# Expert weights loaded during the attention before, low parts moved to VectorE, other slots for rows and queries, and the second attention pass issued ahead of the first

### What is the reference?

```python
x = x + attn_a0(layernorm(x), Wqkv, b_qkv, Wout, b_out)   # 16 heads of 16, ALiBi bias, causal mask
x = x + ffn0(layernorm(x), W_q, keys, down_embed, up_embed, gate_w, up_w, down_w)   # expert block
x = x + attn_b0(layernorm(x))                             # attention over features
x = x + ffn0(layernorm(x), ...)                           # expert block again, same weights
x = x + attn_a1(layernorm(x), W_q, W_k, W_v, W_o)         # 16 heads, 4 key heads, rotary, no mask
x = x + ffn1(...); x = x + scan(...); x = x + ffn1(...)   # the tail

# attention a: p = softmax(q @ k.T / 4 + bias, masked); ctx = p @ v; return ctx @ Wout.T + b_out
# ffn0:
queries = (h @ W_q).reshape(2, n, 64)
routing = einsum('tnd,tdk->tnk', queries, keys)           # top 8 of 64 on two sides, top 8 of the pairs
ew = silu(h . down_embed[indices]) * softmax(scores)
return silu(h @ gate_w) * (h @ up_w) @ down_w + sum(ew * up_embed[indices])
```

### What was edited?

The raw wq, and the left halves of gate and up, get tensors of their own (the memory later holds the queries and the products h) and are loaded in the masked attention. VectorE subtracts the low parts of these three, GpSimd those of the other six, the last five of them between its chunk work. ScalarE's copies are placed anew, and two counters replace one. Queries and router scores come two and three chunks after the transposes of the rows, instead of one and two; the transposes move from chunk 5 to chunk 4, except in the first batch row of the first block. GpSimd's normalisation of a coming row moves after chunk 3 in the first batch row of the first block. In both attentions `scores2` with its masks is issued ahead of `scores1` with its masks.

```diff
@@ -250,15 +250,15 @@
                     key, halves, at = parts[k]
                     raw[k] = Scope(nc, name, short).sb(f"raw{k}", halves.high[at].shape)
 
-        N_H, N_WTS = 4, 7
+        N_EARLY, N_H, N_WTS = 3, 4, 7
         for k in range(N_WTS, len(parts)):
             raw[k] = xn[:, k - N_WTS, :, :].rearrange("p t d -> p (t d)").rearrange("p (c f) -> p c f", c=parts[k][1].high.shape[1])
         sg = s.sb("silu", [P, 2, T])
-        q_row = s.sb("qT", [P, T])
+        q_row, h = g["expert_q"], g["expert_h"]
         qT = [q_row, sg[:, 1, :], q_row, q_row]
         if parts:
-            place_raw(range(N_H))
-        h = s.sb("h", [P, RING, T])
+            raw.update(g["expert_raw"])
+            place_raw(range(N_EARLY, N_H))
         hc = Halves(s.sb("h_high", [P, RING, T], F32R), s.sb("h_low", [P, RING, T], F32R))
         sx, sy = s.sb("sx", [P, U, NKEYS]), s.sb("sy", [P, U, NKEYS])
         tx, ty, ts = s.sb("tx", [P, U, K8]), s.sb("ty", [P, U, K8]), s.sb("ts", [P, U, K8])
@@ -289,9 +289,18 @@
         q_ready, qt_ready, r_ready, r_free = s.sem("q_ready"), s.sem("qt_ready"), s.sem("r_ready"), s.sem("r_free")
         LO, HI = slice(0, LOWKEYS), slice(LOWKEYS, LOWKEYS + NKEYS)
         PR = slice(LOWKEYS + NKEYS, LOWKEYS + NKEYS + K8 * K8)
-        CUTS_BEFORE_ROWS, CUTS_BEFORE_CHUNKS = 0, 6
+        ROWS_AT = [5 if parts else 4, 4]
+        CUTS = {0: (4,), 1: (5,), 2: (6, 7), 3: (8,)} if parts else {}
+        LOWS = {0: (4, 5), 1: (6,), 2: (7,), 3: (8,)} if parts else {}
         part_in = [s.sem(f"part{k}_in") for k in range(len(parts))]
-        w_high, w_low = s.sem("w_high"), s.sem("w_low")
+        w_high, w_first, w_later = s.sem("w_high"), s.sem("w_first"), s.sem("w_later")
+
+        def wait_split(eng, n):
+
+            if parts:
+                eng.wait_ge(w_first, min(n, N_EARLY))
+                at_least(eng, w_later, n - N_EARLY)
+
         block = stack.enter_context(nc.Block())
 
         @block.sync
@@ -299,7 +308,8 @@
             for k, (key, halves, at) in enumerate(parts):
                 if k == N_WTS:
                     sp.wait_ge(transposed, 2)
-                sp.dma_start(raw[k][:], sources[key][at]).then_inc(part_in[k], 16)
+                if k >= N_EARLY:
+                    sp.dma_start(raw[k][:], sources[key][at]).then_inc(part_in[k], 16)
             for dst, src, sem in load_later:
                 sp.dma_start(dst, src).then_inc(sem, 16)
 
@@ -309,7 +319,7 @@
 
                 found = [k for k, part in enumerate(parts) if part[0] == key]
                 if found:
-                    pe.wait_ge(w_low, found[-1 if after else 0] + 1)
+                    wait_split(pe, found[-1 if after else 0] + 1)
 
             def rows(k):
                 pe.wait_ge(xn_ready, k + 1)
@@ -396,11 +406,11 @@
                         down(b, j - LAG)
                     elif b > 0:
                         down(b - 1, NCH - LAG + j)
-                    if b < 2 and j == 5:
+                    if b < 2 and j == ROWS_AT[b]:
                         rows(2 + b)
-                    if b < 2 and j == 6:
+                    if b < 2 and j == ROWS_AT[b] + 2:
                         queries(2 + b)
-                    if b < 2 and j == 7:
+                    if b < 2 and j == ROWS_AT[b] + 3:
                         router(2 + b)
             for j in range(NCH - LAG, NCH):
                 down(B - 1, j)
@@ -410,7 +420,10 @@
             def cut(k):
                 if k < len(parts):
                     key, halves, at = parts[k]
-                    act.wait_ge(part_in[k], 16)
+                    if k < N_EARLY:
+                        act.wait_ge(g["arrived"]["experts"], g["loads"]["experts"])
+                    else:
+                        act.wait_ge(part_in[k], 16)
                     act.activation(halves.high[at], raw[k][:], ACT.Copy).then_inc(w_high, 1)
 
             def high_row(k):
@@ -431,16 +444,17 @@
                 at_least(act, down_done, n - RING + 1)
                 act.activation(hc.high[:, n % RING, :], h[:, n % RING, :], ACT.Copy).then_inc(high_done, 1)
 
-            for k in range(CUTS_BEFORE_ROWS):
-                cut(k)
+            cut(0)
             for k in range(2):
                 high_row(k)
-            for k in range(CUTS_BEFORE_ROWS, CUTS_BEFORE_CHUNKS):
+            for k in range(1, N_EARLY):
                 cut(k)
             for k in range(2):
                 copy_queries(k)
             for k in range(2):
                 copy_scores(k)
+            cut(N_EARLY)
+            wait_split(act, N_H)
             for b in range(B):
                 for j in range(NCH):
                     n = NCH * b + j
@@ -452,13 +466,14 @@
                     if j == (4 if b == 0 else 0):
                         act.wait_ge(arg_ready, b + 1)
                         act.activation(ex[:, :, :], arg[:, :, :], ACT.Exp).then_inc(exp_done, 1)
-                    if b == 0 and j < 3:
-                        cut(CUTS_BEFORE_CHUNKS + j)
-                    if b < 2 and j == 6:
+                    if b == 0:
+                        for k in CUTS.get(j, ()):
+                            cut(k)
+                    if b < 2 and j == ROWS_AT[b] + 1:
                         high_row(2 + b)
-                    if b < 2 and j == 7:
+                    if b < 2 and j == ROWS_AT[b] + 3:
                         copy_queries(2 + b)
-                    if b < 2 and j == 8:
+                    if b < 2 and j == ROWS_AT[b] + 4:
                         copy_scores(2 + b)
             high_part(CHUNKS - 1)
 
@@ -471,18 +486,25 @@
                                               ALU.add, ALU.mult)
                 last.then_inc(xn_ready, 1)
 
-            for k, (key, halves, at) in enumerate(parts):
+            def low_part(k):
+                key, halves, at = parts[k]
                 pool.wait_ge(w_high, k + 1)
-                pool.tensor_tensor(halves.low[at], raw[k][:], halves.high[at], ALU.subtract).then_inc(w_low, 1)
+                pool.tensor_tensor(halves.low[at], raw[k][:], halves.high[at], ALU.subtract).then_inc(w_later, 1)
+
+            if parts:
+                low_part(N_EARLY)
             for b in range(B):
                 for j in range(NCH):
                     n = NCH * b + j
                     pool.wait_ge(high_done, n + 1)
                     pool.tensor_tensor(hc.low[:, j % RING, :], h[:, j % RING, :], hc.high[:, j % RING, :],
                                        ALU.subtract).then_inc(low_done, 1)
-                    if b < 2 and j == 1:
+                    if b == 0:
+                        for k in LOWS.get(j, ()):
+                            low_part(k)
+                    if b < 2 and j == (3 if b == 0 and parts else 1):
                         pool.wait_ge(stats_ready, 1)
-                        at_least(pool, w_low, len(parts))
+                        wait_split(pool, len(parts))
                         pool.wait_ge(transposed, 1 + b)
                         normalise(2 + b)
 
@@ -614,30 +636,38 @@
                 elif part <= len(following):
                     norm_apply(dve, x, following[part - 1], nb_next, xn[:, part - 1, :, :], NT * (part - 1))
 
+            def low_part(k):
+                key, halves, at = parts[k]
+                dve.wait_ge(w_high, k + 1)
+                dve.tensor_tensor(halves.low[at], raw[k][:], halves.high[at], ALU.subtract).then_inc(w_first, 1)
+
             dve.sem_inc(xn_ready, 2)
+            if parts:
+                low_part(0)
             for k in range(2):
                 take(k)
+            if parts:
+                for k in range(1, N_EARLY):
+                    low_part(k)
             cn = Chain(dve, norm_steps, NormBuffers.steps(2 * NT))
             cn.start(0)
             tile_stats(dve, cn, x, [NT * ROWS[k] + t for k in (2, 3) for t in range(NT)], nb)
             dve.tensor_scalar(minus[:, :], nb.mv[:, :, 0], -1.0, None, ALU.mult).then_inc(stats_ready, 1)
-            if parts:
-                dve.wait_ge(w_low, N_H)
             for b in range(B):
                 if b > 0:
                     c.resume(b)
                 for j in range(NCH):
                     product(b, j)
                     if parts and b == 0 and j == FC - 2:
-                        dve.wait_ge(w_low, N_WTS)
+                        wait_split(dve, N_WTS)
                     if b > 0 and j == LAG:
                         add_to_x(b - 1)
+                    if b < 2 and j == ROWS_AT[b] + 1:
+                        take(2 + b)
                     if b == 0 and j < FC:
                         route(0, j)
                     if b > 0 and j < FC - EC:
                         route(b, EC + j)
-                    if b < 2 and j == 6:
-                        take(2 + b)
                     if b + 1 < B and j >= FC:
                         route(b + 1, j - FC)
                     if b == B - 1 and 5 <= j < 8:
@@ -1033,14 +1063,14 @@
```

(30 more changed lines are left out.)

### Where does the old version spend its time?

The page is one execution under the profiler, slowest core; times in us unless marked ns, Lnnn a source line. Parts: engine busy times, 40 slices in busy tenths (PEclk is TensorE's granted clock), DMA queues, the critical chain, the costliest instruction groups (busy, mean ns, idle before and its releaser), DMA issues. The chain is left out here.

```text
span 1573.7 us, 20720 instructions
## 1 busy us (share of the span) xinstructions
PE 1372.8 (87%) x7632; PEld 963.7 (61%) x7632; DVE 1074.9 (68%) x2164; ACT 623.5 (40%) x1159; POOL 341.3 (22%) x305
## 2 busy tenths in 40 slices
PE   3799899768999988999958799999789889889897
PEld 2455454357888877888843334333277668677676
DVE  5665655487687667867758566677366578888765
ACT  1254544443343233333313465666532334333221
POOL 2411100063433303433324140300021001021010
PEclk9799999989999999999977999999989899999899
DMA  5836240040000000000041431400000000000000
GB/s 129 95 46 82 28 57 2 1 156 1 1 1 1 1 1 1 1 1 1 1 76 22 84 61 27 52 2 2 1 1 0 1 1 1 1 0 1 15 14 27
DMA packets 32174, 39.05 MB, mean 25 GB/s; under 512 B 5986, under 2 KB 27210, under 8 KB 31946
## 3 DMA queue, kind: packets, MB, share of 16 engines
q1 hardware_dynamic: 32074, 37.73, 14.1%
HBM read 14.45 MB, written 2.10 MB: 11 GB/s over the span
## 5 line engine op out<-in xcount | busy, mean ns | idle before, releaser
L1314 DVE TENSOR_REDUCE attn_negm<-ps 128x2 f32<-128x1024 f32 (+3 forms) x256 | 255.9, 1021 | 89.9 <-PE ps L928 46.9
L1139 ACT ACTIVATE attn_probs<-ps 128x512 f32<-128x512 f32 (+3 forms) x512 | 237.1, 515 | 178.3 <-PE ps L956 99.5
L481 POOL TENSOR_TENSOR moe_h_low<-moe_h,moe_h_high 128x512 fp32r<-128x512 f32 x96 | 138.2, 1442 | 271.4 <-ACT moe_h_high L432 271.4
L948 PE MATMUL ps<-attn_qs,attn_ks 99*128 99x512 bf16 (+4 forms) x512 | 153.2, 347 | 31.2 <-ACT attn_probs L1139 19.1
L928 PE MATMUL ps<-attn_ks,attn_qs 96*128 96x512 bf16 (+4 forms) x512 | 142.1, 362 | 32.9 <-DMA attn_ks<-attn_part 22.3
L449 ACT ACTIVATE moe_silu<-ps 128x512 f32<-128x512 f32 x96 | 57.5, 599 | 234.2 <-PE ps L355 234.1
L1751 PE MATMUL ps<-sb_f_down,tail_h 128*128 128x256 f32 x512 | 123.5, 387 | 7.2 <-DVEq L2042 7.2
L948 PEld LDWEIGHTS ps<-attn_qs,attn_ks 102*128 102x128 bf16 (+1 forms) x512 | 49.1, 97 | 126.8 <-ACT attn_probs L1139 100.4
L969 PE MATMUL ps<-attn_probs,attn_va 128*32 128x512 f32 (+3 forms) x1024 | 117.7, 533 | 0.0
L1751 PEld LDWEIGHTS ps<-sb_f_down,tail_h 128*128 128x128 f32 x512 | 98.6, 194 | 24.3 <-DVEq L2042 7.3
L2015 DVE TENSOR_TENSOR tail_h<-tail_silu,ps 128x512 f32<-128x512 f32 x64 | 43.6, 682 | 84.7 <-PE ps L1741 54.1
(11 more groups left out here) (336 smaller groups left out, 3238.8 us busy)
## 6 DMA issues: line engine op xcount, KB each, us to landing
attn_qs<-attn_part SPq DMA_DIRECT2D x96, 128.0 KB, 4.7
attn_ks<-attn_part SPq DMA_DIRECT2D x48, 128.0 KB, 7.2
out_x<-x SPq DMA_DIRECT2D x4, 512.0 KB, 2.6
x<-in_x SPq DMA_DIRECT2D x1, 1536.0 KB, 13.4
attn_ks<-attn_part SPq DMA_DIRECT2D x24, 64.0 KB, 4.8
moe_raw<-in_f_gate SPq DMA_DIRECT2D x2, 512.0 KB, 6.7
moe_raw<-in_f_up SPq DMA_DIRECT2D x2, 512.0 KB, 7.9
moe_raw<-in_f_down SPq DMA_DIRECT2D x2, 512.0 KB, 8.7
```

Source lines behind the costliest of these rows:

```text
L481: pool.tensor_tensor(hc.low[:, j % RING, :], h[:, j % RING, :], hc.high[:, j % RING, :], ALU.subtract).then_inc(low_done, 1)
L948: last = pe.matmul(ps[:, SC + k, 0:width2(kt)], ks[0:ROWS2, b % 2, hd % KH, kt * P:(kt + 1) * P], qs[0:ROWS2, b % 2, hd, T - width2(kt):T] ...
L1139: act.activation(pr[:, s2 % RING, j, 0:n], ps[:, SC + k, 0:n], ACT.Exp, scale=HD ** -0.5).then_inc(exp_done, 1)
L1314: dve.tensor_reduce(m, ps[:, 2 * half:2 * half + 2, 0:width1(qt)], AX, ALU.max, negate=True).then_inc(r1_free, 1)
```

### What were the times without the change?

| what | value |
|---|---|
| profiled execution | 1575.52 us, span 1573.7 us |
| TensorE busy | 1372.8 us (87%) |
| VectorE busy | 1074.9 us (68%) |
| ScalarE busy | 623.5 us (40%) |
| GpSimd busy | 341.3 us (22%) |
| 60 to 306 us (masked attention, steps): TensorE / VectorE / ScalarE busy | 220.04 / 145.76 / 122.07 us |
| 310 to 350 us (start of the first expert block) | 25.02 / 30.92 / 17.89 us, GpSimd 22.52 us |
| 905 to 1150 us (unmasked attention, steps) | 222.30 / 151.88 / 145.05 us |

### Faster or slower?

Faster: a run takes 1.1% less time than it did.

The changed kernel takes 1560.84 us, median of four runs (1556.62 to 1561.20), against 1575.96 us for the kernel before: a ratio of 0.9894, with a 95% interval of 0.9867 to 0.9921. That is 15.1 us, less than half of the 34 us forecast.

The account below looks back on a forecast made before the run. TensorE, 87% busy, was taken to bound the kernel almost everywhere, the change winning back only its waits. 9 + 13 + 5 + 7 = 34 us off 1575.6 gave 1542 us, range 1522 to 1564.

Parts of the forecast that it names:

- The unmasked attention (forecast 13 us faster): Unmasked attention: ScalarE's 62 us of waiting for scores shrinks, 0.2 us for each of 64 steps, 13 us in all.
- the slack of 0.4 us that the forecast saw: Unmasked attention: a step takes about 3.4 us with under 3 us of TensorE work; 0.2 us of gain counted.
- The masked attention (forecast 9 us): Masked attention: first-pass masks, about 0.2 us, leave the loop and exponentials start earlier; 0.15 us for 64 steps, 9 us.
- The expert blocks (forecast 5 and 7 us): Expert blocks: 5 us from first chunks starting earlier, 7 us from waits before the queries going away.
- the slots: Expert blocks: the 5.51 us wait for low rows before the queries goes, with smaller ones in other rounds; 7 us.
- the early start: First expert block: queries copied by about 321, chunks starting near 325 instead of 332.30; counted as 5 us.
- That part of it would return: First expert block: ScalarE's wait for GpSimd's low part and rows waiting at chunk 5 return part, leaving 5 us.
- the forecast 350: First expert block: GpSimd finishes a normalisation only near 350 us, so the rows at chunk 5 may wait.

### Why was the prediction wrong?

The direction was right and the size was not: 34 us were forecast, the time fell by 15.1 us, from 1575.96 to 1560.84 us. One term of the sum carries the miss.

**The unmasked attention (forecast 13 us faster): wrong, and the main cause.** In each step of an attention TensorE makes two pairs of first-pass scores (for the row maxima), two pairs of second-pass scores (for ScalarE's exponentials) and one context product. The step of the prediction that failed said that a step of 3.4 us with under 3 us of TensorE work must get 0.2 us shorter when the second pass's scores, and so the exponentials, start earlier. A plain step, one with no other job in it, took 3.38 us before and 3.38 us after. The step is a loop through second-pass scores, exponentials, second-pass scores and context product, and it held one pair of first-pass scores in either order: ahead of the loop's first scores before, behind its last scores after. An earlier start within a step, with the same work between two such starts, gains nothing. With both pairs of first-pass scores put into the wait for the exponentials, the plain step fell to 2.95 us, 55 steps from 245.1 to 231.4 us, and the kernel from 1560.8 to 1546.8 us, which shows both the loop and what it had left. So the slack of 0.4 us that the forecast saw was real; it was the wrong edit to reach it.

**The order cost the unmasked attention almost nothing, too.** From its first context product to its 56th the stage took 244.3 us before and 245.1 after; with its old order put back alone it took 245.0. Some steps with other jobs did get longer. One shows how: ScalarE's copy of the context (0.60 us) used to run while first-pass scores were made. Now second-pass scores come at once, the copy delays the exponentials, TensorE waited 0.24 us at the next pair, and the step took 3.52 us (912.57 to 916.09 us) where it had taken 3.38 (934.56 to 937.94 us). Other steps got shorter by as much. From its first scores to its end the whole stage took 4.4 us more than before. With the old order put back alone 2.1 us of that were still there, most of them (1.3 us) ahead of the first context product, and their cause is open. Another 1.6 us came behind the last context product, where eight output matmuls took 3.57 us instead of 1.97 at a lower granted clock (0.88 against 1.00). That leaves 0.7 us for the order.

**The masked attention (forecast 9 us): right mechanism, somewhat too large.** The first pass's masks did lie in the loop of every step, and moving them behind the exponentials' start took them out. 55 steps fell from 210.6 us to 203.5, that is 7.1 us or 0.13 us a step, where 0.15 had been counted. In the two profiles compared the stage ended 8.3 us earlier: behind those 55 steps another 1.8 us were won, of which about 0.5 came from the order and the rest with a granted clock of 1.00 against 0.92, and 0.6 us were lost at the start. With both attentions back in the old order the kernel took 1562.7 us, only 1.9 us more than the changed kernel, although these steps took their 7 us more; in the profile 3.7 of them were hidden by a start that happened to be that much quicker.

**The expert blocks (forecast 5 and 7 us): near in sum, by some luck in the split.** The first chunk started 9.5 us earlier within its block (8.2 us in, against 17.7), where about 7 had been forecast, and the stage gained 8.5 us. The second block gained 5.0. With the old slots for rows and queries put back alone the blocks took 4.9 and 5.1 us more and the kernel 1568.7 us, so the slots are worth about 10 us, more than the 7 forecast. What is left for the early start is 3.6 us, less than the 5 forecast. That part of it would return was right: TensorE stood 8.0 us before the transposes of the third rows, behind GpSimd's normalisation, which ended at 345.8 us, near the forecast 350. But that wait was not the price by itself: with the rows moved two chunks later it vanished, TensorE waited 6.2 and 4.2 us for VectorE instead, and the block took 222.3 us against 220.2.

**Left out of the sum:** a signal of VectorE that had stood behind three fills at the start of the unmasked attention now stands ahead of them. The way from the second block's last addition to the attention's transposes fell from 5.7 to 3.4 us. The fills took about 1.2 us of it; the other 1.1 us were not traced to a cause.

### What carries over to other kernels?

Before a reordering is priced, walk the loop once around: list what lies between one start of an operation and its next start, along the waits, and price only what the new order takes out of that list. Moving a piece of work from one side of a loop to the other changed nothing; putting it into a wait inside the loop that had room for it was worth its full length, here 0.43 us of 3.38. Measure such a loop between two starts of an operation that no order moves: a stretch that ends at the piece that was moved counts the move itself. And when a wait is removed, look at which engine is next in line: in the first expert block it was VectorE, and in the trace the removal of an 8 us wait for GpSimd did not make the block shorter.

### What did the runs show of the hardware?

The last 11 us of the masked attention, short bursts of TensorE with waits between, ran at a granted clock of 1.00 (2.4 GHz) in the profiles of the kernel before, of the changed kernel, and of the kernel with both old orders. In four other profiles, all with the new order in the masked attention, the same work took about 15 to 16 us at a granted clock of 0.54 to 0.66, most of it at the lower level of 1.2 GHz. These are windows over that end, of the kernel with both old orders and of the kernel with only the unmasked order put back (stretch, length, busy us of PE, PEld, DVE, ACT, POOL, granted clock, DMA share, GB/s):

```profile
299.00:310.00 11.00, 6.69 (x44) 4.30 (x44) 2.06 (x4) 1.80 (x5) 0.00 (x0) 1.00 0.00 0
```

```profile
299.20:314.20 15.00, 10.66 (x44) 6.72 (x44) 2.06 (x4) 1.77 (x6) 0.00 (x0) 0.61 0.00 0
```

The same 44 matmuls were busy 10.66 us instead of 6.69, and this end took 4 us longer. The Trainium skill, page "TensorE: Matmul & The Clock Gate", section "What's actually happening", describes two states, 1.2 and 2.4 GHz, set by how busy the engine has been; the two windows agree with that. Whether the new order brings the lower clock about more often is open: seven profiles are too few, and no run isolated it. The old order does not keep it away from a stage's end: with both old orders the last 13 us of the unmasked attention ran at 0.74, and its two groups of eight output matmuls took 2.93 and 3.78 us instead of 1.97 and 1.99. A lower clock at the masked attention's end would explain why the changed kernel's three runs beside the profiled one took 1560.5 to 1561.2 us and the profiled one 1556.6, and part of why 7 us in the masked steps were hardly seen in the times; those executions were not profiled, so this is not shown.
